# A decoder layer on one core: four retention batches unrolled, the first norms of self attention laid over them, two rings begun at other places

## The chip, the cores and the metric

The kernel runs on one core of a Trainium2 chip. The metric is the device time of one execution in microseconds (us). The core has a matrix engine (TensorE, PE in the profile), three engines for elementwise work (VectorE or DVE, ScalarE or ACT, GpSimd or POOL) and a queue that issues transfers (SyncE or SP). Each engine runs its own instruction stream in order; semaphores tie them together. PE's clock has two levels, 2.4 and 1.2 GHz, shown by the profile as a granted clock of 1.0 and 0.5.

## The reference, cut to what matters

Five stages follow one another for 16 batches of 128 tokens with 128 channels, then tokens are sorted by expert and run through eight expert MLPs:

```
x = layernorm(x + retention(x))            # 8 heads, decayed scores, rms norm, silu gate
x = layernorm(x + xattn(x, ctx)):
    x = ln1(x);  x = x + mha(x, x)         # mha holds attention (16 heads) and a gelu MLP
    x = ln2(x);  x = x + mha(x, ctx)
x = layernorm(x + experts(x))              # top-1 of 8 experts
```

`mha` norms its input once more without the affine part (`_ln`), makes q, k, v, softmax, values, an output projection, and then the MLP with its own norm.

## The kernel before

The work of a stage is cut by batch: a batch is one tile of 128 x 128 tokens by channels. Each engine runs a *slot* per batch index t, and a slot holds the operations of several batches at once, written `op(*at(k))` for batch t-k. So the order on an engine is written out by hand, and one can see it as a ring: after the last operation of slot t comes the first one of slot t+1. Where the ring begins (which operation stands first in the slot) changes nothing inside a long row of slots. It changes where the loop's branch falls, and where the slots of two stages are laid into each other.

`run_phases` drives an engine through the five phases: retention, `self_att`, `mlp1`, `cross_att`, `mlp2`. A phase has a number of slots written straight ("peel"), a hardware loop of two slots per turn up to batch 16, and a straight tail of `skew` slots that drains the pipeline. In that tail a table `lead` says how many slots of the *next* phase follow each slot: `lead = {1: 1}` means one next-phase slot after slot 17 (t - 16 = 1). mlp phases have a peel of 16, so they are written straight from end to end, and their table may hold negative keys. I call such a next-phase slot a lead slot and count them from 0.

What stands around the change, with the line numbers of the profile:

- Retention on PE: values and gate (L321), transposes of o (L359), scores (L339), transposes of y (L367), output projection `project_out` (L374), q and k (L313), weighted values (L350). On DVE: `rotate` (L481, L483), `gated_y` (L525), `decayed` (L498), `residual` (L532), statistics (L539, L545), `normed_o` (L517), `guarded` (L550), `normed` (L555). ACT transposes back `y_transposed` (L430). `gated_y` feeds L367, this L430, this L374, and this `residual` of the same DVE slot.
- Self attention on DVE: the first norms of a batch are `guarded` (L931), `statistics` (L917), `mean_and_variance` (L925), `centred` (L937), `normed` (L946, waits for a power on POOL, L1084), the second statistics (L954, L962), `second_guarded` (L968) and `second_normed` (L974, waits for L1090 on POOL). Then come `maximum` (L988, four per batch, waits for PE's scores L706), the maxima split in two (L995, L1000), `seeds_times_denominators` (L1008), `seeds_times_values` (L1015, waits for PE's L760), `divided` (L1022) and `residual` (L1030). PE's output projection L773 waits for `divided`.
- PE's first self attention scores (`scores` of batch 0, L706) reuse banks of retention, so they wait until DVE has done all four norm steps (up to L550) of retention's batch 15.
- mlp1: PE transposes the normed tile (L1181, waits for DVE's `normed` L1302), up (L1189), down (L1199); DVE adds the residual in `finished` (L1309). DVE's slot 4 of mlp1 also holds one large context operation (L468) and a copy (L1366).

## Time and profile before

| | |
|---|---|
| median of 3 runs | 641.97 us (639.85 to 674.87) |
| profiled execution | 639.85 us, span 638.1 us |
| PE busy | 527.6 us (83%) |
| weight loads (PEld) | 386.6 us (61%) |
| DVE busy | 391.0 us (61%) |
| ACT busy | 325.9 us (51%) |
| POOL busy | 258.4 us (40%) |
| mean granted PE clock | 0.92 |

Retention takes the span from 4 to about 112 us, self attention to about 275, mlp1 to about 321, cross attention and mlp2 to about 520, sorting and experts the rest. Inside the stages the order is dense; the gaps stand where two stages meet. A row of the timeline gives start, duration, engine, line, operation, output<-input, shapes, and in brackets how long the engine sat idle before it and who ended that.

### The profile page before, as it was taken

Reading aid. Unit: us, or ns where it says so; the run is one execution under the profiler, and the core shown is the slowest. Engines: PE = TensorE matmul, PEld = TensorE weight load, DVE = VectorE, ACT = ScalarE, POOL = GpSimd, SP = SyncE. Lnnn points to the kernel's source line nnn. Section 1 sums busy time; section 2 is a strip of 40 time slices with the busy share of each in tenths; the row PEclk is TensorE's granted clock in tenths of the full one; section 3 lists DMA queues with packets and bytes.
Section 4 is the critical chain, followed back from the end, with each engine's and each line's share of the span. In section 5 each row is a group of like instructions: output and inputs, shape, how many; then the busy total and the mean of one; then the engine's idle time right before and its main releaser. Section 6 shows DMA issues by size and latency. Waiting matters only on the chain. (4 is left out here: it accounts for less than half of the span.)

```text
span 638.1 us, 19179 instructions
## 1 busy us (share of the span) xinstructions
PE 527.6 (83%) x6214; PEld 386.6 (61%) x6215; DVE 391.0 (61%) x1308; ACT 325.9 (51%) x851; POOL 258.4 (40%) x405
## 2 busy tenths in 40 slices
PE   5888884899999999879799999999979950388881
PEld 2344442677776677578667777777768940166661
DVE  2878886467667667667335766675456760056662
ACT  3555662546655656567435666656647730143330
POOL 1365554334444344467311232222124627225554
PEclk9998997899999999999859999999979975599995
DMA  8300069100000000000000000000000001220000
GB/s 216 94 9 12 12 154 316 49 3 2 3 3 3 0 1 1 2 2 2 2 2 2 3 3 3 3 0 0 2 2 2 2 1 46 56 65 20 19 17 9
DMA packets 18047, 18.18 MB, mean 28 GB/s; under 512 B 5006, under 2 KB 14991, under 8 KB 17819
## 3 DMA queue, kind: packets, MB, share of 16 engines
q1 hardware_dynamic: 16731, 15.20, 8.3%
q0 software_dynamic: 1248, 2.11, 1.0%
q8 instruction: 38, 0.62, 0.4%
q14 instruction: 30, 0.25, 0.1%
HBM read 15.19 MB, written 4.08 MB: 30 GB/s over the span
## 5 line engine op out<-in xcount | busy, mean ns | idle before, releaser
L988 DVE TENSOR_REDUCE mx<-bank 128x4 f32<-128x512 f32 (+1 forms) x128 | 65.9, 578 | 34.1 <-PE bank L706 34.0
L859 ACT ACTIVATE arena<-bank 128x512 f32<-128x512 f32 (+1 forms) x128 | 67.3, 595 | 6.7 <-PE bank L736 6.7
L1090 POOL TENSOR_TENSOR rs<-ve,mhalf 128x1 f32<-128x1 f32 x32 | 22.0, 688 | 97.2 <-DVE ve L968 97.2
L1104 POOL TENSOR_SCALAR_AFFINE_SELECT arena<-arena 128x512 f32<-128x512 f32 x64 | 38.8, 641 | 29.8 <-PE bank L760 22.5
L706 PEld LDWEIGHTS bank<-kT,qT 32*128 32x128 f32 x1024 | 33.3, 194 | 20.4 <-issue 18.0
L716 PEld LDWEIGHTS bank<-qT,kT 32*128 32x128 f32 (+1 forms) x1024 | 30.6, 167 | 20.1 <-DVE mx L988 18.8
L706 PE MATMUL bank<-kT,qT 32*128 32x128 f32 (+1 forms) x1024 | 38.7, 289 | 2.9 <-ACT arena L859 2.7
L716 PE MATMUL bank<-qT,kT 32*128 32x128 f32 (+1 forms) x1024 | 37.5, 284 | 3.9 <-DVE mx L988 3.9
L1022 DVE SCALAR_TENSOR_TENSOR oN<-twice,o 128x512 f32<-128x512 f32 x32 | 22.4, 698 | 29.8 <-PE bank L773 29.6
L760 PEld LDWEIGHTS bank<-arena,vv 128*32 128x32 f32 (+1 forms) x1024 | 28.4, 112 | 15.5 <-issue 11.1
L1699 POOL DMA_INDIRECT out<-yo,number x23 | 23.8, 1034 | 33.2 <-DVE yo L1674 30.7
L865 ACT ACTIVATE lnD<-bank 128x512 f32<-128x512 f32 x32 | 19.1, 597 | 34.8 <-PE bank L747 33.5
L747 PE MATMUL bank<-arena,ones 128*32 128x512 f32 (+1 forms) x256 | 35.0, 619 | 2.2 <-ACT arena L859 2.2
L760 PE MATMUL bank<-arena,vv 128*32 128x128 f32 (+1 forms) x1024 | 35.1, 279 | 1.4 <-issue 1.0
L1610 ACT ACTIVATE arena<-bank 128x352 f32<-128x352 f32 x23 | 10.7, 464 | 44.5 <-PE bank L1573 44.5
L585 POOL TENSOR_TENSOR arena<-arena,mhalf 128x8 f32<-128x8 f32 x16 | 26.3, 1643 | 15.5 <-DVE arena L510 15.5
L1015 DVE SCALAR_TENSOR_TENSOR o<-bank,seed 128x512 f32<-128x512 f32 x32 | 22.1, 690 | 16.5 <-ACT seed L872 7.4
L827 ACT ACTIVATE qT<-bank 128x512 f32<-128x512 f32 x32 | 19.1, 597 | 23.2 <-PE bank L677 22.9
L1572 PE MATMUL bank<-egu,arena 128*128 x46 | 21.1, 542 | 10.4 <-DVE arena L1637 9.8
L1565 PE MATMUL bank<-ident,arena 128*128 128x128 f32 x23 | 6.7, 293 | 27.6 <-DVE arena L1631 27.6
L1096 POOL TENSOR_TENSOR r<-xa,a2li1b 128x128 f32<-128x128 f32 x16 | 7.8, 488 | 53.1 <-DVE xo L1030 53.1
L1377 POOL TENSOR_TENSOR m_rs<-m_ve,mhalf 128x1 f32<-128x1 f32 x32 | 18.6, 582 | 24.5 <-DVE m_ve L1296 23.1
(201 smaller groups left out, 1436.2 us busy)
## 6 DMA issues: line engine op xcount, KB each, us to landing
egu<-in_egu SPq DMA_DIRECT2D x1, 2816.0 KB, 12.1
sorted_x<-in_blank_rows SPq DMA_DIRECT2D x1, 1483.5 KB, 7.0
arena<-sorted_x SPq DMA_DIRECT2D x23, 64.5 KB, 1.9
xT<-in_xT SPq DMA_DIRECT2D x16, 64.0 KB, 2.0
edn<-in_edn SPq DMA_DIRECT2D x2, 512.0 KB, 14.1
a1li<-in_a_li SPq DMA_DIRECT2D x3, 256.0 KB, 3.0
a2li<-in_a_li SPq DMA_DIRECT2D x3, 256.0 KB, 3.9
decay<-in_decay SPq DMA_DIRECT2D x1, 512.0 KB, 4.6
```

Source lines behind the costliest of these rows:

```text
L585: pool.tensor_tensor(rrs[p][:, :], rms[p][:, :], mhalf[:, :], ALU.pow).then_inc(R["rs"].sem, 1)
L706: last = pe.matmul(bS[g][:, hg * TK:(hg + 1) * TK], qT[p][rows_of(g), hg * S:(hg + 1) * S], kT[p][rows_of(g), hg * TK:(hg + 1) * TK], star ...
L716: pe.matmul(bS[g][0:TK, hg * S:(hg + 1) * S], kT[p][rows_of(g), hg * TK:(hg + 1) * TK], qT[p][rows_of(g), hg * S:(hg + 1) * S], start=(hg ...
L747: last = pe.matmul(bD[rows_of(g), :], ones[0:TK, 0:32], E[p][0:TK, g, :], start=True, stop=True)
L760: last = pe.matmul(bO[rows_of(g), hg * S:(hg + 1) * S], vv[p][0:TK, h * AD:(h + 1) * AD], weights[0:TK, g, hg * S:(hg + 1) * S], start=Tru ...
L859: act.activation(E[p][0:TK, g, :], bS[g][0:TK, :], ACT.Exp).then_inc(P["ex"].sem, 1)
L988: dve.tensor_reduce(mx[p][:, g, :], bS[g][:, 0:HG * TK].rearrange("p (h t) -> p h t", h=HG), AX.X, ALU.max, negate=True).then_inc(P["max"] ...
L1015: dve.scalar_tensor_tensor(o1[:, :], bO[:, :], -1.0, seed[:, :], ALU.mult, ALU.mult).then_inc(P["o1"].sem, 1)
L1022: dve.scalar_tensor_tensor(oN[:, :], twice[:, :], -2.0, o1[:, :], ALU.add, ALU.mult).then_inc(P["on"].sem, 1)
L1090: pool.tensor_tensor(rs2[p][:, :], ve2[p][:, :], mhalf[:, 0:1], ALU.pow).then_inc(P["xp"].sem, 1)
L1104: pool.affine_select(EM[:, g, :].rearrange("p (h s) -> p h s", h=HG), E[p][:, g, :].rearrange("p (h s) -> p h s", h=HG), [[0, HG], [-1, S] ...
L1699: pool.indirect_dma_start(out.rearrange("b s c -> (b s) c"), bass.IndirectOffsetOnAxis(ap=number[p][:, :], axis=0), yo[p][:, :], None, bou ...
```

## The change

Four edits:

1. `run_phases` reads `unrolled_from`; for retention it is 12. The loop covers slots 6 to 11, and slots 12 to 19 are straight. Lead slots may now follow slots 12 to 15 too.
2. Self attention's DVE ring begins eight operations earlier: `maximum` to `low_part` stand first in the slot, with a batch offset one larger.
3. Retention's GpSimd ring begins at `gate`, with its offset one larger.
4. The lead tables of retention (all engines) and of mlp1 (DVE and GpSimd) are new.

```diff
-        if phase["peel"] < B:
-            with eng.Fori(phase["peel"] // 2, B // 2) as i:
+        unrolled = phase.get("unrolled_from", B)
+        if phase["peel"] < unrolled:
+            with eng.Fori(phase["peel"] // 2, unrolled // 2) as i:
                 slot(batch_at(i * 2, 0))
                 slot(batch_at(i * 2 + 1, 1))
-        for t in range(B, B + phase["skew"][name]):
+        for t in range(unrolled, B + phase["skew"][name]):
...
             def slot(at):
+                gate(*at(1))
                 inverse_rms(*at(2))
                 inverse_deviation(*at(3))
-                gate(*at(0))
...
                     if self_attention:
+                        maximum(*at(5), 0)
+                        maximum(*at(5), 1)
+                        maximum(*at(5), 2)
+                        maximum(*at(5), 3)
+                        second_guarded(*at(3))
+                        divided(*at(7))
+                        high_part(*at(5))
+                        low_part(*at(5))
                         residual(*at(7))
...
                         seeds_times_values(*at(6))
-                        maximum(*at(4), 0)
-                        maximum(*at(4), 1)
-                        maximum(*at(4), 2)
-                        maximum(*at(4), 3)
-                        second_guarded(*at(2))
-                        divided(*at(6))
-                        high_part(*at(4))
-                        low_part(*at(4))
...
-        retention["lead"] = {"tensor": {2: 1, 3: 1}, "scalar": {2: 1, 3: 1}, "vector": {0: 2, 1: 2}, "gpsimd": {1: 2}}
+        retention["unrolled_from"] = 12
+        retention["lead"] = {"tensor": {1: 1, 2: 1, 3: 1}, "scalar": {1: 2}, "vector": {-4: 1, -3: 1, -2: 1, -1: 1, 0: 1},
+                             "gpsimd": {-2: 1, -1: 1, 0: 1}}
...
-                        "vector": {-3: 1, -2: 1, -1: 1, 0: 1, 2: 1, 4: 1}, "gpsimd": {-1: 1, 0: 1, 1: 1, 3: 1, 4: 1}}
+                        "vector": {-5: 1, -4: 1, -3: 1, 0: 1, 2: 1, 4: 1}, "gpsimd": {-3: 1, 0: 1, 1: 1, 3: 1, 4: 1}}
```

**Place A, PE where retention ends.** Before, PE's order from the last weighted values of retention (L350) to the first scores of self attention (L706) is:

```order
L350 MATMUL bank<-arena 32x128 x8
L359 MATMUL bank<-ident,arena 128x128 x2
L367 MATMUL bank<-ident,arena 128x128 x2
L374 MATMUL bank<-wo,arena 128x128 x2
L664 MATMUL bank<-ident,nat 128x128
L367 MATMUL bank<-ident,arena 128x128 x2
L374 MATMUL bank<-wo,arena 128x128 x2
L677 MATMUL bank<-xnT,a1wq 128x128 x4
L686 MATMUL bank<-ynT,a1wk 128x128 x4
L696 MATMUL bank<-a1wv,ynT 128x512
L664 MATMUL bank<-ident,nat 128x128
L706 MATMUL bank<-kT,qT 128x128 x16
```

In the changed kernel, whose line numbers are one higher, it is:

```order
L351 MATMUL bank<-arena 32x128 x8
L665 MATMUL bank<-ident,nat 128x128
L360 MATMUL bank<-ident,arena 128x128 x2
L368 MATMUL bank<-ident,arena 128x128 x2
L375 MATMUL bank<-wo,arena 128x128 x2
L678 MATMUL bank<-xnT,a1wq 128x128 x4
L687 MATMUL bank<-ynT,a1wk 128x128 x4
L697 MATMUL bank<-a1wv,ynT 128x512
L665 MATMUL bank<-ident,nat 128x128
L368 MATMUL bank<-ident,arena 128x128 x2
L375 MATMUL bank<-wo,arena 128x128 x2
L707 MATMUL bank<-kT,qT 128x128 x16
```

The projections of self attention's batch 0 (and the transpose of batch 1) now stand ahead of retention's last transposes and last output projection.

**Place B, DVE where self attention ends.** Before, the last two `divided` (L1022) on DVE and what stands around them:

```order
L1015 SCALAR_TENSOR_TENSOR o<-bank,seed 128x512
L1022 SCALAR_TENSOR_TENSOR oN<-twice,o 128x512
L1283 BN_STATS m_st<-xo 128x6
L1302 TENSOR_SCALAR m_nat<-xo,m_mv,m_rs 128x128
L1290 BN_AGGR m_mv<-m_st 128x2
L1296 TENSOR_SCALAR m_ve<-m_mv 128x1
L468 TENSOR_TENSOR ctxn<-x,crs 77x1024
L1366 COPY x<-token 128x16
L1030 TENSOR_TENSOR xo<-bank,r 128x128
```

In the changed kernel the same rows, from the `seeds_times_values` of batch 15 on:

```order
L1016 SCALAR_TENSOR_TENSOR o<-bank,seed 128x512
L1284 BN_STATS m_st<-xo 128x6
L1303 TENSOR_SCALAR m_nat<-xo,m_mv,m_rs 128x128
L1291 BN_AGGR m_mv<-m_st 128x2
L1297 TENSOR_SCALAR m_ve<-m_mv 128x1
L469 TENSOR_TENSOR ctxn<-x,crs 77x1024
L1367 COPY x<-token 128x16
L1023 SCALAR_TENSOR_TENSOR oN<-twice,o 128x512
L1031 TENSOR_TENSOR xo<-bank,r 128x128
```

The lead slot of mlp1 keeps its place after the slot, but the slot now ends at `seeds_times_values`, so the lead slot stands between that and `divided`.

**Place C, DVE where retention ends.** Before, the tail slot 17 of retention ends at L550, and two lead slots of self attention stand between it and the next `gated_y` (L525). Rows 2 to 9 are the first of the two; the second reads alike, with L974 in it:

```order
L550 TENSOR_SCALAR r_ve<-r_mv 128x1
L931 TENSOR_SCALAR ve<-mv 128x1
L917 BN_STATS st<-x 128x6
L925 BN_AGGR mv<-st 128x2
L937 SCALAR_TENSOR_TENSOR lnt<-x,mv,a1g 128x128
L946 SCALAR_TENSOR_TENSOR xa<-lnt,rs,a1b 128x128
L954 BN_STATS st<-xa 128x6
L962 BN_AGGR mv<-st 128x2
L968 TENSOR_SCALAR ve<-mv 128x1
```

In the changed kernel that first group stands after slot 14, ahead of the `rotate` (L482, L484) of slot 15, and slot 17 is followed by slot 18 at once:

```order
L551 TENSOR_SCALAR r_ve<-r_mv 128x1
L932 TENSOR_SCALAR ve<-mv 128x1
L918 BN_STATS st<-x 128x6
L926 BN_AGGR mv<-st 128x2
L938 SCALAR_TENSOR_TENSOR lnt<-x,mv,a1g 128x128
L947 SCALAR_TENSOR_TENSOR xa<-lnt,rs,a1b 128x128
L955 BN_STATS st<-xa 128x6
L963 BN_AGGR mv<-st 128x2
L482 TENSOR_TENSOR arena<-bank,cos_t 128x256
L484 TENSOR_TENSOR arena<-bank,sin_t 128x256
```

The second group stands after slot 15, and a third, which before came after all of retention, after slot 16.

## Rows read from the trace of the kernel before

**Rows 1.** Windows view: stretch, its length, busy us by engine, PEclk, DMA

```profile
66.00:96.00 30.00, 26.23 (x202) 13.66 (x198) 25.89 (x82) 18.98 (x66) 17.29 (x17) 1.00 0.38 89
96.10:109.60 13.50, 4.94 (x35) 2.49 (x35) 9.96 (x41) 2.42 (x7) 7.43 (x9) 0.74 0.98 338
```

**Rows 2.** Windows view: three stretches at PE's clock changes

```profile
303.94:307.35 3.41, 1.20 (x11) 1.04 (x10) 2.83 (x11) 1.14 (x4) 1.80 (x5) 1.00 0.01 2
307.35:310.76 3.41, 3.41 (x17) 3.27 (x18) 0.00 (x0) 1.30 (x5) 0.19 (x1) 0.50 0.00 0
...
321.00:338.07 17.07, 16.63 (x149) 11.97 (x149) 5.97 (x23) 7.10 (x13) 2.35 (x5) 0.50 0.01 3
```

**Rows 3.** Groups by line, DVE in 66 to 96 us: one line's waits

```profile
L532 DVE TENSOR_TENSOR zt<-bank,xin 128x128 f32<-128x128 f32 x6 | 1.8, 292 | 1.8 <-PE bank L374 1.7
```

**Rows 4.** Timeline of DVE: a loop turn in retention

```profile
75.24 0.15 DVE L550 TENSOR_SCALAR r_ve<-r_mv 128x1 f32<-128x1 f32 x1
75.51 0.42 DVE L481 TENSOR_TENSOR arena<-bank,cos_t 128x256 f32<-128x256 f32 x1
```

**Rows 5.** Timeline of DVE: the tail of retention

```profile
104.62 0.14 DVE L931 TENSOR_SCALAR ve<-mv 128x1 f32<-128x1 f32 x1
...
109.65 0.43 DVE L525 TENSOR_TENSOR arena<-arena 128x256 f32<-128x256 f32 x1
...
112.55 0.29 DVE L532 TENSOR_TENSOR zt<-bank,xin 128x128 f32<-128x128 f32 x1 [2.22 <-PE bank L374]
...
113.64 0.15 DVE L550 TENSOR_SCALAR r_ve<-r_mv 128x1 f32<-128x1 f32 x1
```

**Rows 6.** Timeline of PE: from retention into self attention

```profile
108.47 0.45 PE L664 MATMUL bank<-ident,nat 128*128 128x128 f32 x1 [5.28 <-DVE nat L974]
...
112.30 1.91 PE L677 MATMUL bank<-xnT,a1wq 128*128 128x128 f32 x8
...
117.15 1.17 PE L706 MATMUL bank<-kT,qT 32*128 32x128 f32 x32
118.26 1.16 PE L677 MATMUL bank<-xnT,a1wq 128*128 128x128 f32 x8
```

**Rows 7.** Timeline of DVE: the end of self attention

```profile
261.49 2.48 DVE L988 TENSOR_REDUCE mx<-bank 128x4 f32<-128x512 f32 x4 [0.58 <-PE bank L706]
...
268.87 1.05 DVE L1022 SCALAR_TENSOR_TENSOR oN<-twice,o 128x512 f32<-128x512 f32 x1
269.84 0.28 DVE L1283 BATCH_NORM_STATS2 m_st<-xo 128x6 f32<-128x128 f32 x1
...
274.67 0.29 DVE L1283 BATCH_NORM_STATS2 m_st<-xo 128x6 f32<-128x128 f32 x1
...
275.63 1.22 DVE L468 TENSOR_TENSOR ctxn<-x,crs 77x1024 f32<-77x1024 f32 x1
```

**Rows 8.** Timeline of PE: the end of self attention

```profile
274.81 1.16 PE L773 MATMUL bank<-a1li,oN 128*128 128x128 f32 x8 [2.00 <-DVE oN L1022]
```

**Rows 9.** Timeline of PE: from mlp1 into cross attention

```profile
302.80 0.30 PE L1181 MATMUL bank<-ident,m_nat 128*128 128x128 f32 x1 [1.32 <-DVE m_nat L1302]
...
307.26 0.37 PE L1181 MATMUL bank<-ident,m_nat 128*128 128x128 f32 x1 [2.21 <-DVE m_nat L1302]
...
307.89 2.00 PE L1189 MATMUL bank<-n3T,a1li 128*128 128x128 f32 x8
309.68 1.59 PE L1199 MATMUL bank<-a1li,arena 128*128 128x128 f32 x8
311.10 1.06 PE L1189 MATMUL bank<-n3T,a1li 128*128 128x128 f32 x8
```

**Rows 10.** Timeline of DVE: norms in mlp1, and one wait for POOL

```profile
292.12 0.56 DVE L1302 TENSOR_SCALAR m_nat<-xo,m_mv,m_rs 128x128 f32<-128x128 f32 x1
...
296.12 0.34 DVE L1302 TENSOR_SCALAR m_nat<-xo,m_mv,m_rs 128x128 f32<-128x128 f32 x1
...
304.09 0.35 DVE L946 SCALAR_TENSOR_TENSOR xa<-lnt,rs,a2b 128x128 f32<-128x128 f32 x1 [1.15 <-POOL r L1389]
```

## Prediction

> **What bounds the kernel now.** I first read the windows view by stage, then the timeline of each engine where two stages meet. In the middle of retention DVE is busy 25.89 of 30 us and PE 26.23 [rows 1]: both are near their limit, and DVE waits for PE's L374 only 1.8 us in 6 slots, 0.3 each [rows 3]. In the tail, 96.1 to 109.6 us, PE works 4.94 of 13.5 us and its granted clock is 0.74 [rows 1]. The reason stands in the DVE timeline: from 104.62 to 109.65 us it runs two lead slots of self attention, and only then `gated_y` of retention's last batch [rows 5], for which all PE work behind it waits; PE sat idle 5.28 us before L664 [rows 6]. After that PE runs the projections of batch 0 at half clock (1.91 us for eight matmuls at 112.30, 1.16 at 118.26) and starts the first scores at 117.15 [rows 6]. The middle of self attention is bound by PE. At its end PE waits 2.00 us for `divided` [rows 8]. mlp1 is bound by PE too, until DVE's lead slots of cross attention open gaps of 1.32 and 2.21 us [rows 9]; behind the second the clock fell for 3.41 us, and further on for 17.07 us [rows 2]. The change touches exactly these three seams, so I cost each of them.
>
> **Seam 1, retention into self attention.** (a) Two loop turns go. Across one, L481 starts 0.27 us after L550 [rows 4], of which I put 0.2 down to the turn: -0.3 for both together, hidden or not. (b) Five lead slots now stand behind DVE slots 12 to 16. The first two hold three statistics instructions, about 0.5 us, and mostly go into the 0.3 us per slot that DVE waits anyway: +0.2. Each of the other three is a full group. Two of them took 104.62 to 109.65, so 2.5 us each [rows 5]. DVE can hide 0.3 of each; beside retention, POOL has its own power ahead of those that the second and third group wait for, which I put at 0.3 more for these. So 2.2 + 2.5 + 2.7. With (a) DVE is 7.3 us late at slot 17, less about 0.6 that the first two lead slots took behind slot 16 before: 6.7. (c) Slot 17 is now followed by slot 18 at once. The last `gated_y` stood at 109.65; it moves by +6.7, by -5.0 for the two groups ahead of it, and by -0.3 for L374 at full clock: to 111.0, 1.35 us *later* than before. So the 5 us stall is not removed, it is spread over three slots, and the third group, which before lay beside PE's projections, costs something for the first time. (d) The gain is on PE (place A): after the output projection of batch 14, PE runs q, k, v of batch 0 and the transpose of batch 1. Slot 17 begins at about 107.4, its L374 ends some 2.1 us later (109.65 to 112.55 was 2.9 at half clock [rows 5]). The projections take 3.6 us at full clock (1.16 for q [rows 6], the others alike), so PE is through at 113.0, while DVE finishes slots 17 and 18. (e) But ACT now has `tokens(1)` and `values(0)` ahead of `y_transposed(15)`, and PE the same work ahead of L367 and L374. From 113.0 on the chain is, as an estimate: ACT about 1.4 us with the small transposes, L374 0.7, DVE's `residual` to L550. That last piece runs from 112.55 to about 113.8 [rows 5], 1.25 us. The first scores wait for it: 116.4, against 117.15. That is -0.7 us with PE at full clock. At half clock the three projections cost 0.85 more each (1.91 against 1.16 is 0.75, v somewhat more), +1.8 us. PE idles about 2 us after each full group, and a stretch with 1.20 us of PE work in 3.41 was followed by the low clock [rows 2], so either is open. I take +0.5 between them; bounds -2 and +4 (half clock already under slots 15 to 17).
>
> The timeline shows for (b) `normed` L1302 at 0.56 us where a POOL instruction starts with it and 0.34 where it does not [rows 10]. The Trainium skill ("SBUF — State Buffer", practical consequences) says that a DVE instruction with two SBUF inputs or in a two-port mode and a GpSimd one that reads SBUF lock each other out for a whole instruction. By it, groups laid beside retention's POOL work would each cost about 0.2 us more, and the sum would be 0.6 us higher.
>
> **Seam 2, self attention into mlp1.** The new begin of the ring changes this seam (place B). A lead slot of mlp1 stood behind `divided` and ahead of `residual`, where DVE waited for PE anyway. Now it stands behind `seeds_times_values`. Such a lead slot is 0.96 us (274.67 to 275.63 [rows 7]). Slot 19: it stands ahead of the last maxima, which waited 0.58 us [rows 7]: +0.4, and PE's scores by key wait for these maxima. Slot 20: it was behind `divided` (268.87, then 269.84 [rows 7]) and is now ahead of it; L773 had hardly any slack there: +0.5 on top. Slot 21: lead slot 4 also has the context operation of 1.22 us and a copy, together 274.67 to 276.9, 2.3 us [rows 7], and all of it is now ahead of the last `divided`, for which PE waited 2.00 us already [rows 8]: +2.3. PE works in order, so every transpose and up-projection of mlp1 is behind this L773, and from there mlp1 is bound by PE: nothing gives it back. Sum +3.2, I take 3.1. PE's gap grows from 2.00 to above 4 us, twice the gap of 2.21 that the low clock followed [rows 2, 9]. Part of that lies beside ACT's table load for gelu. The cost is between 0 and one stretch of 3.41 us at half clock, 1.7: I take 0.7. In the loop of self attention the turn now falls ahead of the maxima, which wait about half a microsecond ([rows 7] has 0.58), more than the 0.2 of a turn: nothing.
>
> **Seam 3, mlp1 into cross attention.** Lead slots 0 to 2 of DVE come two slots earlier, lead slot 0 of POOL too. The gap of 1.32 us before L1181 [rows 9] moves with lead slot 2 and does not go; as its mlp slot now still has statistics of its own, +0.2. But between it and lead slot 3 DVE has two slots to catch up, and the `normed` of lead slot 3 no longer waits 1.15 us for POOL [rows 10], since POOL is not held by the power that waited for DVE. The gap of 2.21 shrinks to about 1.3: -0.9. With it the low clock behind it should go: L1189 took 2.00 and L1199 1.59 where 1.06 is the rule [rows 9], together -1.5. Sum -2.2; bounds 0 and -3. Nothing else moves: cross attention, mlp2 and the experts keep their order. Retention's GpSimd ring has the same cyclic order as before; nothing.
>
> **Sum.** +0.5 + 3.1 + 0.7 - 2.2 = +2.1 us on the profiled execution of 639.85 us (span 638.1, 1.75 around it): 642. The median of the runs shown is 2.1 us above that execution, and the run of 674.87 is too far off to compare with. I put the time at **643 us**.
>
> **The rivals.**
> - *The long low stretch goes (faster).* The 17.07 us at half clock at the start of cross attention hold 16.63 us of PE work [rows 2]; half of that, 8.3 us, is the most they cost. Where they begin is not tied to an instruction, and the change moves everything ahead of them by microseconds. If they shrink to one stretch of 3.41, the cost falls by 6 to 7: 636. Against: the gap ahead of it keeps its length. 0.20.
> - *The clock stays low behind the new gap (slower).* Seam 2 opens PE's longest gap of any stage bound by PE. If the low clock then lasts as long as in cross attention, mlp1 loses 6 to 8 us on top, and seam 1 at half clock 1.3 more: 651 to 653. It decides against me once it lasts longer than two stretches. Against: behind the 2.21 us gap it lasted one stretch. 0.15.
> - *The spreading pays in full.* If PE, not DVE, is what limits retention's last slots, groups laid there cost nothing, DVE reaches slot 18 some 5 us earlier, seam 1 is worth -5 and the time is 637. PE's 26.23 busy us of 30 speak for it, DVE's 25.89 and the 0.3 us of wait per slot against [rows 1, 3]. 0.10.
> - *Seam 2 costs nothing*, because L773 of the last batch is late for another reason: -3, 640. The order rows and the wait of 2.00 speak against it. This lies within my own case's width.
>
> **How the numbers follow.** My own case, 0.55, reaches from 638 to 648: its bounds are -2 and +4 for seam 1, 0 and +1.7 for the clock at seam 2, 0 and -3 for seam 3, not all at once. With the faster rivals down to 633 and the slower one up to 652, about 0.2 is left out. 2% of 641.97 is 12.8 us (about what a measurement can tell from no change). Faster than 629 needs two faster rivals at once: 0.04. Slower than 654.8 needs the slower rival and the upper bound of seam 1: 0.06. Same: 0.90.
>
> **What would show it.** Seam 1: DVE's L551 groups followed by L932, three times 2.5 us; last L526 near 111 us; first L707 within 2 us of 117. If it is at 113, the third rival is right. Seam 2: L1023 of batch 15 directly behind L1367, PE idle above 4 us before L774 (its L773), where it was 2.00. If the distance from first scores to the end of self attention is unchanged, I am wrong there. Seam 3: no wait of L947 for POOL above 0.5 us, PE gaps of about 1.4 before L1182 twice, no low clock next to them. And the list of low stretches tells the two clock rivals.

## The result, and the profile after

| | before | after |
|---|---|---|
| median | 646.72 us of 12 runs (639.41 to 674.87) | 650.5 us of 12 runs (646.79 to 672.96) |
| profiled execution, span | 639.85 us, 638.1 | 649.68 us, 647.8 |
| ratio of the runs | 1 | 1.0122 (1.0097 to 1.0147) |
| mean granted PE clock | 0.92 | 0.911 |

The change made the kernel 1.2% slower, some 8 us, where my sum had 2.1. (In this ratio and in those below the executions that the clock disturbed are left out, and which of `before` that takes away differs from round to round, so the plain medians differ by less, 3.8 us here, and ratios compare within one table only.)

**Seam 1 after.** The timeline of DVE of the changed kernel (rows are start, duration, engine, line, operation and the idle time before it; lines are one higher than before):

```profile
92.08 0.14 DVE L932 TENSOR_SCALAR ve<-mv 128x1 f32<-128x1 f32 x1
...
93.36 0.35 DVE L947 SCALAR_TENSOR_TENSOR xa<-lnt,rs,a1b 128x128 f32<-128x128 f32 x1 [0.62 <-POOL rs L1085]
...
94.40 0.42 DVE L482 TENSOR_TENSOR arena<-bank,cos_t 128x256 f32<-128x256 f32 x1
...
99.35 0.14 DVE L969 TENSOR_SCALAR ve<-mv 128x1 f32<-128x1 f32 x1
...
102.20 0.43 DVE L526 TENSOR_TENSOR arena<-arena 128x256 f32<-128x256 f32 x1
...
106.48 0.14 DVE L969 TENSOR_SCALAR ve<-mv 128x1 f32<-128x1 f32 x1
...
109.38 0.43 DVE L526 TENSOR_TENSOR arena<-arena 128x256 f32<-128x256 f32 x1
...
113.73 0.42 DVE L526 TENSOR_TENSOR arena<-arena 128x256 f32<-128x256 f32 x1
...
118.86 0.29 DVE L533 TENSOR_TENSOR zt<-bank,xin 128x128 f32<-128x128 f32 x1 [3.92 <-PE bank L375]
```

The three full groups take 92.08 to 94.40, 99.35 to 102.20 and 106.48 to 109.38: 2.3, 2.85 and 2.9 us. The last `gated_y` stands at 113.73; before it stood at 109.65 [rows 5]. This profile was 1.4 us late before the change could act (the first line of the table below), so the change moved it 2.7 us. The `gated_y` one batch earlier, at 109.38 here, stood before at

```profile
100.85 0.43 DVE L525 TENSOR_TENSOR arena<-arena 128x256 f32<-128x256 f32 x1
```

which is 7.1 us later by the same count. PE's timeline of the changed kernel:

```profile
102.68 0.69 PE L368 MATMUL bank<-ident,arena 128*128 128x128 f32 x2 [2.18 <-DVE arena L526]
...
109.86 0.69 PE L368 MATMUL bank<-ident,arena 128*128 128x128 f32 x2 [2.60 <-DVE arena L526]
...
112.04 1.92 PE L678 MATMUL bank<-xnT,a1wq 128*128 128x128 f32 x8
113.75 1.91 PE L687 MATMUL bank<-ynT,a1wk 128*128 128x128 f32 x8
...
118.11 0.71 PE L375 MATMUL bank<-wo,arena 128*128 128x128 f32 x4 [1.09 <-ACT arena L431]
120.46 1.17 PE L707 MATMUL bank<-kT,qT 32*128 32x128 f32 x32 [1.64 <-DVE r_ve L551]
```

The one gap of 5.28 us [rows 6] has become gaps of 2.18 and 2.60 in the slots before, and the projections still run at half clock (q and k 1.9 us each, as q in [rows 6]).

**Seam 2 after.** DVE, then PE, of the changed kernel:

```profile
280.75 0.69 DVE L1016 SCALAR_TENSOR_TENSOR o<-bank,seed 128x512 f32<-128x512 f32 x1 [0.74 <-issue]
...
282.31 1.22 DVE L469 TENSOR_TENSOR ctxn<-x,crs 77x1024 f32<-77x1024 f32 x1
283.57 0.18 DVE L1367 COPY x<-token 128x16 int32<-128x16 int32 x1
283.68 0.69 DVE L1023 SCALAR_TENSOR_TENSOR oN<-twice,o 128x512 f32<-128x512 f32 x1
```

```profile
269.22 1.90 PE L717 MATMUL bank<-qT,kT 32*128 32x128 f32 x32 [2.13 <-DVE mx L989]
...
277.92 1.16 PE L774 MATMUL bank<-a1li,oN 128*128 128x128 f32 x8 [0.99 <-DVE oN L1023]
...
284.43 2.08 PE L774 MATMUL bank<-a1li,oN 128*128 128x128 f32 x8 [3.79 <-DVE oN L1023]
286.29 0.42 PE L1182 MATMUL bank<-ident,m_nat 128*128 128x128 f32 x1
286.51 1.91 PE L1190 MATMUL bank<-n3T,a1li 128*128 128x128 f32 x8
```

The gap ahead of the last output projection is 3.79 us where it was 2.00 [rows 8], the lead slot with the context operation stands ahead of L1023, and PE runs the projection and what follows at half clock.

**Seam 3 after.** PE of the changed kernel:

```profile
309.97 0.30 PE L1182 MATMUL bank<-ident,m_nat 128*128 128x128 f32 x1 [1.65 <-DVE m_nat L1303]
...
317.60 0.30 PE L1182 MATMUL bank<-ident,m_nat 128*128 128x128 f32 x1 [1.67 <-DVE m_nat L1303]
...
319.12 1.06 PE L1200 MATMUL bank<-a1li,arena 128*128 128x128 f32 x8
```

Two gaps, 1.65 and 1.67 us in place of 1.32 and 2.21 [rows 9], and full clock behind them. The windows view of the changed kernel over three of its stretches of low clock (columns as in [rows 1]):

```profile
129.60:136.40 6.80, 6.48 (x52) 5.51 (x56) 4.16 (x13) 1.96 (x5) 2.90 (x6) 0.50 0.01 2
283.20:290.00 6.80, 5.57 (x26) 5.58 (x27) 2.21 (x8) 3.22 (x7) 2.48 (x4) 0.50 0.00 0
...
327.60:348.10 20.50, 18.91 (x182) 13.86 (x182) 7.76 (x29) 7.09 (x13) 2.34 (x5) 0.50 0.01 2
```

**Where the time went.** I cut each profile at the starts of PE rows that every kernel has: the output projection of retention's batch 7, the first and the last scores of self attention, its last output projection, the first scores of cross attention and its last output projection. In us:

| stretch | before | after | difference |
|---|---|---|---|
| to batch 7's output projection | 67.96 | 69.37 | +1.4 |
| to the first scores (seam 1) | 49.19 | 51.09 | +1.9 |
| self attention to the last scores | 143.11 | 144.47 | +1.4 |
| to its last output projection (seam 2) | 14.55 | 19.50 | +4.95 |
| mlp1 to cross attention's first scores (seam 3) | 42.13 | 41.42 | -0.7 |
| cross attention | 159.88 | 160.90 | +1.0 |
| mlp2 and experts | 147.85 | 147.65 | -0.2 |

The sum is +9.7, the difference of the two profiled executions. The first line is not the change's: over 18 profiles of kernels with the same start it lies between 67.3 and 70.7 without following the change.

### The profile page after: what moved, and what is told of

Its sections match the earlier page's. It is cut to its first block and busy times, and to the rows that moved or that the text cites. A ratio compares the mean times of both kernels' runs of the same rounds, so it can differ in the third digit from the quotient of the medians.

```text
span 647.8 us, 19087 instructions
## 1 busy us (share of the span) xinstructions
PE 534.7 (83%) x6214; PEld 392.0 (61%) x6215; DVE 389.9 (60%) x1308; ACT 325.8 (50%) x851; POOL 258.6 (40%) x405
## 5 line engine op out<-in xcount | busy, mean ns | idle before, releaser
L860 ACT ACTIVATE arena<-bank 128x512 f32<-128x512 f32 (+1 forms) x128 | 67.3, 595 | 7.4 <-PE bank L737 7.4
L717 PEld LDWEIGHTS bank<-qT,kT 32*128 32x128 f32 (+1 forms) x1024 | 32.0, 173 | 20.9 <-DVE mx L989 19.4
L717 PE MATMUL bank<-qT,kT 32*128 32x128 f32 (+1 forms) x1024 | 39.1, 292 | 4.4 <-DVE mx L989 4.4
L1023 DVE SCALAR_TENSOR_TENSOR oN<-twice,o 128x512 f32<-128x512 f32 x32 | 22.5, 703 | 29.9 <-PE bank L774 29.9
```

The source lines that it names most:

```text
L717: pe.matmul(bS[g][0:TK, hg * S:(hg + 1) * S], kT[p][rows_of(g), hg * TK:(hg + 1) * TK], qT[p][rows_of(g), hg * S:(hg + 1) * S], start=(hg ...
L860: act.activation(E[p][0:TK, g, :], bS[g][0:TK, :], ACT.Exp).then_inc(P["ex"].sem, 1)
L1023: dve.scalar_tensor_tensor(oN[:, :], twice[:, :], -2.0, o1[:, :], ALU.add, ALU.mult).then_inc(P["on"].sem, 1)
```

## The experiments

### First: parts of the change alone

`a_seam2_old`, the changed kernel with seam 2's order undone (DVE's slots 17 and up as before):

```diff
-                        maximum(*at(5), 0)
+                        t, _ = at(0)
+                        ending = isinstance(t, int) and t >= 17
+                        if not ending or t == 17:
+                            maximum(*at(5), 0)
...
                         seeds_times_values(*at(6))
+                        if ending:
+                            maximum(*at(4), 0)
...
```

> The changed kernel, but from slot 17 of self attention on, DVE's slot has its operations in the order of before, so that mlp1's lead slots stand behind divided again and ahead of residual. Theory A (the new begin of DVE's ring costs seam 2): the waits of PE before its last output projections go back to about 2.0 us, no low clock there, and the time falls by 5 to 6 us against the changed kernel, to a ratio of about 1.002 to 1.004 against before. Theory B (what was lost lies in retention's tail, the lead slots that now stand behind slots 14 to 16): less than 1.5 us of change, the ratio stays near 1.010.

`b_ring`, the kernel before with the new begin of DVE's ring, and `b_mlp1lead`, the kernel before with mlp1's new lead table:

```diff
                     if self_attention:
+                        maximum(*at(5), 0)
...
+                        low_part(*at(5))
                         residual(*at(7))
...
-                        maximum(*at(4), 0)
...
-                        low_part(*at(4))
```

```diff
-                        "vector": {-3: 1, -2: 1, -1: 1, 0: 1, 2: 1, 4: 1}, "gpsimd": {-1: 1, 0: 1, 1: 1, 3: 1, 4: 1}}
+                        "vector": {-5: 1, -4: 1, -3: 1, 0: 1, 2: 1, 4: 1}, "gpsimd": {-3: 1, 0: 1, 1: 1, 3: 1, 4: 1}}
```

> The kernel before with the second edit alone: self attention's DVE ring begins at maximum, all lead tables and the loop as before. Theory A: the last two divided of self attention come behind a lead slot each, the last one behind the context operation too; +3.4 us by order, and 0 to 3 us more by the low clock behind longer gaps: ratio 1.005 to 1.010. Theory B: the ring's begin changes nothing by itself, ratio 1.000 to 1.002.

> The kernel before with mlp1's new lead table alone (seam 3). Theory A: the gap of 2.21 us before the transpose falls to about 1.7, no wait for GpSimd at the second group's normed, and the stretch at half clock behind it goes: -2 us, ratio 0.997. Rival: the gap moves and nothing is saved, 1.000, since the next wait for the first maxima of cross attention ends where DVE ends.

`a_fill2`, the changed kernel with matmuls on the identity in PE's gaps of seam 2. `fill` is used by all that follow:

```diff
+        def fill(pe, at, calls, dst):
+            t, _ = at(0)
+            for _ in range(calls.get(t, 0) if isinstance(t, int) else 0):
+                pe.matmul(dst, ident[:, :], ident[:, :], start=True, stop=True)
...
+                        fill(pe, at, {17: 6}, bK[:, 0:128])
                         scores_by_key(*at(2))
                         transpose_maxima(*at(2))
+                        fill(pe, at, {18: 3, 19: 12}, bK[:, 0:128])
                         project_out(*at(4))
```

> The changed kernel with 21 matmuls of the identity by itself added on PE where self attention ends (6 ahead of the last scores by key, 3 and 12 ahead of the last two output projections), into free columns of a bank that nobody reads; the result is not changed. They fill PE's waits of 2.13, 0.99 and 3.79 us. Theory C (half of what was lost at this seam is the clock, not the order): no half clock between 265 and 290 us, -2.5 us against the changed kernel, ratio about 1.008. Theory D (the order alone): no gain, or a loss of the time by which the added matmuls overrun the gaps, 0 to +1 us.

In the tables "low clock" is the length of the stretch at half clock that begins near the start of cross attention, in the profiled execution.

| kernel | median (runs) us | ratio to before | seam 2 | seam 3 | cross | low clock in cross |
|---|---|---|---|---|---|---|
| before (profile shown) | 648.95 (11) | 1 | 14.55 | 42.13 | 159.9 | 17.1 |
| `a_seam2_old` | 651.6 (6) | 1.0051 (0.9962 to 1.014) | 14.19 | 40.22 | 171.3 | 44.4 |
| `b_ring` | 664.7 (6) | not given | 18.28 | 41.94 | 181.3 | 61.4 |
| `b_mlp1lead` | 659.5 (6) | 1.0232 (1.0153 to 1.031) | 14.55 | 40.36 | 185.9 | 75.1 |
| `a_fill2` | 659.5 (6) | 1.0152 (1.0046 to 1.0258) | 17.91 | 40.23 | 178.7 | 54.6 |

The times say little: the 5 to 6 us that `a_seam2_old` should have gained do not show, and `b_mlp1lead`, which I expected to be faster, came out 2.3% slower. (`before` ran from 640.87 to 674.04 in the same round, `b_mlp1lead` from 656.6 to 666.0.) The profiles say why. The windows view of `b_mlp1lead`:

```profile
312.00:319.00 7.00, 5.52 (x62) 4.17 (x61) 2.59 (x12) 3.64 (x10) 2.85 (x6) 1.00 0.00 0
319.30:394.40 75.10, 73.63 (x657) 54.28 (x658) 26.14 (x90) 26.75 (x54) 10.33 (x21) 0.50 0.01 2
394.40:420.00 25.60, 25.60 (x429) 18.99 (x432) 17.56 (x57) 15.62 (x34) 6.73 (x14) 1.00 0.01 3
```

In cross attention the low clock lasted 75.1 us, against 17.07 in [rows 2], and cross attention took 26 us longer. In code that no edit touches, this one stretch outweighs everything the change does. None of the six executions of `b_mlp1lead` was among the short ones of `before`, so what lies ahead of the stretch may help to set its length; that stays open. Stage by stage the profiles are clear, though. Seam 2 is back at 14.2 with the old order. The lead table takes mlp1 with seam 3 from 42.1 to 40.4. And `a_fill2` separates order from clock: with full clock, which the kernel before has there too, the seam takes 17.91, so the order alone costs 3.36 us, and the clock the other 1.6 of the 4.95.

### Second: filling the first gap of cross attention

`b_warm` and `a_warm` are before and after with one edit; `a_warm_s2old` is `a_seam2_old` with it:

```diff
                         weighted_values(*at(2))
+                        fill(pe, at, {1: 6}, bO[:, 0:128])
                         scores_by_key(*at(1))
```

`a_warm_all` is `a_warm` with the fillings of `a_fill2`, and in retention:

```diff
                 scores(*at(2))
+                t, _ = at(0)
+                if isinstance(t, int) and t >= 17:
+                    wait(pe, R["rope"], B - 1, 2)
+                fill(pe, at, {17: 7, 18: 8}, bQK[:, 0:128])
                 transpose_y(*at(4))
```

> The kernel before, with six more matmuls of 128x128 (0.27 us each, on the identity, their result unused) on PE in the first slots of cross attention, where PE waits about 1.8 us for the maxima ahead of L716 while the low clock lasts. Theory C (the half-clock stretch at the start of cross attention hangs on this gap, and its length, 17 us in one profile and 41 to 75 us in others, is what makes executions differ): the stretch is gone or 3 to 7 us long, a profile of 632 to 635 us, and the runs of this kernel lie within 3 us of each other. Rival D (the length of the stretch has nothing to do with the gap): it stays 17 us or more, the times are 640 to 675 as before.

> The changed kernel with the same six matmuls at the start of cross attention. Theory C, and the sum from the two profiles (seam 1 +1.9, low clock behind the first scores +1.5, seam 2 +6.2, seam 3 -1.9): 7.5 to 9 us above the kernel before with the same addition, so 640 to 644. Rival E (the change costs only what its order costs, +2.1, and the rest of the measured +8 was the low stretch of cross attention being longer by chance): 1 to 3 us above it.

> The changed kernel with the six matmuls, and from slot 17 of self attention on, DVE's slot is written in the old order, so that the lead slots of mlp1 again stand behind `divided` (the slots before keep the new ring). Theory A (seam 2 carries +6.2 us, 3.35 of it order and 2.85 clock): 5.5 to 6.5 us below the changed kernel with the six matmuls. Rival B (seam 2's order is hidden behind something else, and the loss comes from seam 1): less than 2 us below.

> The changed kernel with the six matmuls at cross attention, and more of them in the gaps of the two other seams: 7 and 8 in PE's slots 17 and 18 of retention ahead of L368, 6 ahead of self attention's last scores by key, 3 and 12 ahead of its last two output projections. The order on every engine stays. If the clock's part is 0.8 to 2.7 at seam 1 (half-clock projections and the stretch behind the first scores) and 2.85 at seam 2: 4 to 6 us below the changed kernel with six matmuls alone. If the low clock at these seams does not hang on the gaps: no more than 1 us below, or slower, as added matmuls then only delay.

| kernel | median (range, runs) us | ratio to before | seam 1 | seam 2 | cross | low clock in cross |
|---|---|---|---|---|---|---|
| before | 651.59 (638.75 to 675.04, 23) | 1 | | | | |
| `b_warm` | 645.97 (635.17 to 670.49, 12) | 0.9938 (0.9899 to 0.9977) | 49.3 | 14.55 | 156.5 | 6.8 |
| `a_warm` | 653.61 (651.8 to 672.79, 6) | 1.0199 (1.013 to 1.0269) | 50.8 | 19.50 | 165.4 | 27.3 |
| `a_warm_s2old` | 651.25 (649.59 to 655.58, 6) | 1.0165 (1.0088 to 1.0242) | 51.0 | 14.20 | 175.1 | 44.4 |
| `a_warm_all` | 648.95 (638.8 to 671.97, 12) | 1.0011 (0.9939 to 1.0083) | 49.8 | 17.91 | 167.1 | 30.7 |

A miss, in the main: three profiles still have the long stretch, and `b_warm` still spreads from 635 to 670 us. `a_warm_s2old` came out 2.4 us under `a_warm`, not the 5.5 to 6.5 expected, with a low stretch that was 17 us longer. PE's timeline of `b_warm` (whose lines are five higher than before, so `project_v` is L701) shows where it now begins:

```profile
329.15 1.05 PE L701 MATMUL bank<-a2wv,cnT 64*77 64x512 f32 x2 [1.62 <-ACT qT L833]
330.14 1.57 PE L711 MATMUL bank<-kT,qT 32*128 32x77 f32 x32
331.64 1.94 PE L752 MATMUL bank<-arena,ones 77*32 77x512 f32 x8
```

There is a second gap, 1.62 us ahead of `project_v` one slot later, and the clock falls 1.1 to 2.1 us behind it in the four profiles. In the kernel before PE is already at half clock there, comes later and waits only 0.44 us, so the gap looked like nothing. The parts at seams 1 and 2 came out. PE's timeline of `a_warm_all` (`project_out` is L783, the filling L149):

```profile
113.72 1.06 PE L687 MATMUL bank<-xnT,a1wq 128*128 128x128 f32 x8
114.62 1.06 PE L696 MATMUL bank<-ynT,a1wk 128*128 128x128 f32 x8
...
120.43 1.17 PE L716 MATMUL bank<-kT,qT 32*128 32x128 f32 x32 [1.64 <-DVE r_ve L560]
...
278.44 2.95 PE L149 MATMUL bank<-ident 128*128 128x128 f32 x24
282.30 1.16 PE L783 MATMUL bank<-a1li,oN 128*128 128x128 f32 x8 [0.92 <-DVE oN L1035]
283.30 0.27 PE L1194 MATMUL bank<-ident,m_nat 128*128 128x128 f32 x1
283.40 1.06 PE L1202 MATMUL bank<-n3T,a1li 128*128 128x128 f32 x8
```

With the gaps filled, the projections take 1.06 us instead of 1.9, and seam 1 takes 49.8 us. That is 1.3 us under the 51.1 of the changed kernel and 0.6 over the 49.2 of the kernel before. The 0.6 is not what the order alone costs, for the 49.2 hold half clock too: the fourth round below brings the kernel before to 47.36 with its own tail filled, 2.4 us less. So the order costs 1.9 us where both are at half clock and up to 2.4 with both filled, where the added matmuls may have a share.

### Third: filling both gaps

```diff
+                        t, _ = at(0)
+                        if isinstance(t, int) and t == 2:
+                            after(pe, 0, freed["bD"])
+                        fill(pe, at, {2: 6}, bD[:, 0:128])
                         project_v(*at(1))
                         scores(*at(1))
...
+                        fill(pe, at, {1: 6}, bO[:, 0:128])
                         scores_by_key(*at(1))
```

`b_warm2` and `a_warm2` are before and after with this, `b_warm2_s3` is `b_warm2` with mlp1's new table, and `a_warm2_seam1` is `a_warm2` with mlp1's old table and seam 2's old order, so seam 1 alone.

> The kernel before with six added matmuls ahead of cross attention's first scores by key and six more one slot later ahead of its project_v (L696 of before), where the earlier profiles with the first six alone show PE idle for 1.62 us with the low clock beginning 1 to 3 us behind it. Theory C2 (each PE gap of about 1.7 us in this stretch can bring the low clock, the second as well as the first): no low clock between the first scores and the last output projection of cross attention, that stretch 152 to 155 us long (159.9 in the kernel before, 156.5 with the first gap filled and 6.8 us of low clock), runs of 632 to 638 us with none above 645. Rival D (the low clock there does not hang on gaps): the same two or three groups of times about 10 us apart as before.

> The same with mlp1's new lead table, seam 3 of the change alone. From the last output projection of self attention to the first scores of cross attention the kernel before takes 42.1 us, and the two runs with the new table and no low clock there took 40.2 to 40.4: so 1.8 us less in that stretch, and 1.5 to 2 us less than the kernel with the twelve matmuls alone. Rival: the gain at the seam is used up by a longer low clock in cross attention, and the times are the same or higher, as in the run of the lead table alone.

> The changed kernel with the twelve matmuls in cross attention. If the cross attention stretch is now free of low clock in both kernels, the distance to the kernel before with the same twelve is the change's own: +1.8 at seam 1, 0 to +1.3 for the clock behind the first scores, +4.95 at seam 2, -0.7 in mlp1 with its low clock: +6 to +8 us. If the order alone counted (my prediction's sum), +2 us.

> The twelve matmuls and seam 1's part of the change alone (retention unrolled from slot 12, its lead tables, GpSimd's ring, DVE's ring until slot 16; seam 2 and mlp1 as before). From the output projection of retention's batch 7 to the first scores: 51.0 us against 49.2 in the kernel before, +1.8; behind it 0 to +1.3 of low clock; nothing else: 2 to 3 us slower than the kernel before with the twelve. Rival (spreading pays by itself, and the loss is seam 2's alone): equal or faster.

| kernel | median (range, runs) us | ratio to before | seam 1 | seam 2 | cross |
|---|---|---|---|---|---|
| before | 649.07 (638.39 to 675.66, 24) | 1 | | | |
| `b_warm2` | 634.53 (631.57 to 636.65, 6) | 0.9861 (0.9809 to 0.9914) | 49.35 | 14.55 | 153.4 |
| `b_warm2_s3` | 634.64 (630.69 to 635.81, 6) | 0.9868 (0.9817 to 0.9919) | 48.96 | 14.55 | 153.4 |
| `a_warm2` | 642.47 (641.42 to 644.67, 12) | 1.0025 (1.0004 to 1.0046) | 50.95 | 19.50 | 155.2 |
| `a_warm2_seam1` | 636.26 (634.32 to 641.71, 12) | 0.9939 (0.99 to 0.9978) | 51.02 | 14.19 | 153.4 |

This is the base the case needed. The spread of 37 us shrinks to 5, the median falls by 14.5 us, and in the windows view of `b_warm2` PE is at full clock and busy from the second filling on:

```profile
320.30:330.30 10.00, 9.52 (x133) 8.54 (x133) 4.64 (x18) 5.15 (x10) 2.35 (x5) 1.00 0.01 2
330.00:380.00 50.00, 49.31 (x843) 36.46 (x843) 32.59 (x106) 32.44 (x67) 12.37 (x25) 1.00 0.01 3
```

On it the whole change costs 642.47 - 634.53 = 7.9 us, 1.25%, with ranges that do not touch. That is close to the 1.0122 of the result, so that loss was not the luck of a long stretch. Seam 1 alone is 1.7 us slower in the median, with ranges that overlap, and 1.7 us longer in the stage (51.02 against 49.35). mlp1's table gives its 1.4 to 1.8 us in the stage (41.98 against 43.37 here, 40.36 against 42.13 above), but in the median nothing that six runs can show. Each of these pairs also has one low stretch fewer with the new table, so the stage's gain is not the order's alone.

### Fourth: what was still open

`b_warm2_ring` is `b_warm2` with the edit of `b_ring`. `b_second` has the second filling only. `s1_dve` is `a_warm2_seam1` with two tables taken back:

```diff
-        retention["lead"] = {"tensor": {1: 1, 2: 1, 3: 1}, "scalar": {1: 2}, "vector": {-4: 1, -3: 1, -2: 1, -1: 1, 0: 1},
+        retention["lead"] = {"tensor": {2: 1, 3: 1}, "scalar": {2: 1, 3: 1}, "vector": {-4: 1, -3: 1, -2: 1, -1: 1, 0: 1},
```

`best1` is `b_warm2_s3` with retention's tail filled:

```diff
+                t, _ = at(0)
+                if isinstance(t, int) and t >= 17:
+                    wait(pe, R["rope"], B - 1, 2)
+                fill(pe, at, {18: 4, 19: 4}, bQK[:, 0:128])
                 transpose_y(*at(4))
...
                 weighted_values(*at(2))
+                fill(pe, at, {18: 18}, bQK[:, 0:128])
```

> The kernel before with the twelve matmuls in cross attention, and DVE's ring of self attention begun at the maxima as in the change; everything else old. My theory of seam 2 (three lead slots of mlp1 now stand ahead of the maxima and of `divided`: 0.4, 0.5 and 2.3 us, and the low clock behind the longer gap): from the last scores to the last output projection of self attention 18 to 19.5 us against 14.55, and the kernel 3.5 to 5.5 us slower than the one with the twelve matmuls alone (634.5), so 638 to 640. Rival (the ring costs something only together with seam 1's tables): under 1 us.

> Seam 1's part of the change with the twelve matmuls, but TensorE's and ScalarE's lead tables of retention are the old ones, so PE's projections of self attention's batch 0 stand again behind retention's last output projection. By the terms of my sum, DVE's spreading alone moves the last gated_y 1.35 us later (measured in the change: 2.7), and PE's new order gives 2 us at full clock (0.9 at half). So the first scores come 1.4 to 2.7 us later than in the kernel before, and 0 to 2 us later than with the whole of seam 1. Rival (PE's and ScalarE's new order is what delays the end of retention, since L367 and L374 of the last batch now wait behind the projections): first scores earlier than with the whole of seam 1, by 1 us or more.

> The kernel before with only the second six of the twelve matmuls, those ahead of project_v one slot later; the gap of 1.78 us ahead of the first scores by key stays. With only the first six the low clock began behind the second gap, and times of 635 to 670 were seen. Theory (either gap alone suffices to bring the low clock): a stretch of 17 us or more beginning at 320 to 322 us in the profile, times again in groups from 638 to 675. Rival (only the second gap keeps the clock low, the first brings one short stretch): low clock of 3 to 7 us there, times of 634 to 640 without the high groups.

> Before with the twelve matmuls and mlp1's new lead table, and 4, 18 and 4 more matmuls in the gaps of 1.15, 5.28 and 1.21 us that PE has at retention's end. If the low clock of 13.7 us there hangs on these gaps: PE's output projection and the three projections of batch 0 take 0.7 and 1.1 us in place of 1.2 and 1.9, the first scores come 2 to 2.5 us earlier (from the output projection of batch 7: 46.7 to 47.2 us against 49.2), and the kernel takes 630 to 632 us in the median. If not, or if the added matmuls delay the tail: 634 to 636.

| kernel | median (range, runs) us | ratio to before | seam 1 | seam 2 | cross |
|---|---|---|---|---|---|
| before | 650.69 (641.39 to 675.31, 11) | 1 | | | |
| `b_warm2_ring` | 637.59 (634.36 to 640.42, 6) | 0.986 (0.9775 to 0.9946) | 48.98 | 18.28 | 153.4 |
| `s1_dve` | 637.34 (635.29 to 638.8, 6) | 0.986 (0.9783 to 0.9938) | 51.62 | 14.19 | 153.4 |
| `b_second` | 637.16 (635.42 to 640.25, 6) | 0.986 (0.9781 to 0.9939) | 49.20 | 14.55 | 157.4 |
| `best1` | 633.54 (627.0 to 635.31, 6) | 0.9785 (0.9697 to 0.9872) | 47.36 | 14.54 | 155.2 |

*Ring alone:* seam 2 grows by 3.73 us in an otherwise old kernel, as expected, so in the stage the rival is out. The median is 3.1 us above `b_warm2`, a little under the 3.5 I gave as the least, but `b_warm2` ran in the round before, where the kernel before had a median 1.6 us lower, and the ranges overlap; how much of the 3.1 is the ring's the medians do not tell. *DVE's spreading alone:* seam 1 takes 51.62, +2.4 over before; with PE's and ScalarE's new order it is 51.02. The timeline of PE of `s1_dve` shows the old order behind the later tail:

```profile
112.37 0.69 PE L373 MATMUL bank<-ident,arena 128*128 128x128 f32 x2 [1.75 <-DVE arena L531]
113.53 1.22 PE L380 MATMUL bank<-wo,arena 128*128 128x128 f32 x4 [0.47 <-ACT arena L436]
114.55 1.91 PE L683 MATMUL bank<-xnT,a1wq 128*128 128x128 f32 x8
...
119.17 1.17 PE L712 MATMUL bank<-kT,qT 32*128 32x128 f32 x32 [0.20 <-issue]
```

So moving PE's projections forward gives back 0.6 of the 2.4 us that the spread costs, if that: the low clock in this tail lasted one stretch of 3.4 us longer than in `a_warm2_seam1`, and no run parts the two. *The second gap alone:* my theory that either gap suffices fell. `b_second`, PE's timeline (`project_v` is L701):

```profile
321.35 1.11 PE L721 MATMUL bank<-qT,kT 32*77 32x128 f32 x32 [1.77 <-DVE mx L998]
...
329.51 2.85 PE L148 MATMUL bank<-ident 128*128 128x128 f32 x12
332.29 1.39 PE L701 MATMUL bank<-a2wv,cnT 64*77 64x512 f32 x2
333.62 1.13 PE L711 MATMUL bank<-kT,qT 32*128 32x77 f32 x32
```

The first gap brings the low clock, but with the second one filled it ends at 333.0 us, after 10.2 us; none of the six executions went above 641. With the first filled and the second open it went to 670 (`b_warm`). So the second gap is the one that matters for the long stretch. *Retention's tail:* the filling there works, PE's timeline of `best1`:

```profile
103.17 4.18 PE L148 MATMUL bank<-ident 128*128 128x128 f32 x36
108.62 0.30 PE L674 MATMUL bank<-ident,nat 128*128 128x128 f32 x1 [1.26 <-DVE nat L989]
...
111.74 1.06 PE L687 MATMUL bank<-xnT,a1wq 128*128 128x128 f32 x8
...
115.70 1.17 PE L716 MATMUL bank<-kT,qT 32*128 32x128 f32 x32 [0.17 <-issue]
```

The projections run at full clock and seam 1 is 47.36 us, 1.8 under before, somewhat short of the 2 to 2.5 expected. The median of 633.54 is 1 us under those of `b_warm2` and `b_warm2_s3` from the round before, within their ranges. It is the lowest median of the study; the ratio puts it 2.15% under before.

## Why the prediction was wrong

The range of 633 to 652 held the median of 650.5, but by luck: my own case ended at 648, and what lay above was there for a slower rival that did not come about as written. The value of 643 and its reason did not hold. What failed is the price of PE's half clock, at seam 1, behind it and at seam 2, and with it step (c) of seam 1.

- **Seam 1, the groups: right.** 2.2, 2.5 and 2.7 us of delay were forecast for the three groups, each 0.3 shorter than the group itself because DVE waits that long anyway. The groups measured 2.3, 2.85 and 2.9, and `s1_dve` shows that they cost and do not hide, and the rival of spreading that pays in full is out (first scores at 120.46, not 113). DVE was 7.1 us late in slot 17, against 6.7.
- **Seam 1, steps (c) and (e): mis-sized.** Step (c) put the last `gated_y` 1.35 us later; it came 2.7 us later. Of the 1.3 us between, 0.4 are the 7.1, and 0.9 are slot 17: I had made it 0.3 shorter, with PE at full clock, but PE was at half clock (its L375 took 1.22 us) and the slot took 0.6 longer. Step (e) then took +0.5, between -0.7 at full clock and +1.8 at half clock. Measured are +1.9 at half clock and +0.6 with the projections at full clock (`a_warm_all`). The full-clock end was too good mostly by what step (c) lacked, and the choice between the ends was wrong: my own terms had PE idling after each group, and [rows 2] already showed low clock behind such idling. There was no row for full clock. That +1.8 met +1.9 is in part luck: step (c) was short by 1.3, and the piece from the last `gated_y` to the first scores, 7.5 us before and 6.7 after, came out 1.2 better than the +0.45 that the half-clock end gave it.
- **Behind the first scores: not priced.** Low clock lasted 6.8 us instead of one stretch of 3.4, and self attention took 144.47 instead of 143.11. No single pair tells how much of it is the change's: `b_warm2`, with old seams, also took 144.38, and `b_warm2_s3`, without low clock there, 141.61. Over all 18 profiles it leans one way. The nine kernels with the new seam 1 all had 6.8 us of low clock there, and this part took 144.3 us on average; of the nine with the old one two had 6.8, six 3.4 and one none, and the average is 143.2. A stretch of 3.4 us costs 1.3 to 1.5 here.
- **Seam 2, the order: right.** 3.1 forecast, 3.36 measured at full clock. The clock was mis-sized: 0.7 taken of at most 1.7. Measured are 1.6 us up to the last output projection, since the gap of 2.13 us at 269 got a stretch of its own, and 1.2 in mlp1 behind it (41.42 against 40.2 to 40.4 in the five kernels that had the new table and no low clock there): 2.8 together. My upper bound allowed a single stretch for two gaps.
- **Seam 3: right, with some luck.** -2.2 forecast; the new table with full clock behind it gives 42.13 - 40.24 = -1.9. The second gap only came down to 1.67, not to 1.3, and DVE no longer waits for POOL. That the low clock goes with the gap was no certainty: with the old table (gap of 2.2 to 2.3 us) it stood behind the gap in five of eight profiles, with the new one (1.66 or 1.67 us) in two of ten.
- **The rivals.** Neither clock rival came out as written. The long stretch neither went nor moved to mlp1. It stayed where it was, +1.0 us in this pair, and by the times and mean clocks of the executions that were not profiled, its length differs from one to the next by more than the whole change is worth. I had made my sum against one execution and taken its 17.07 us for a property of the kernel.
- **The rule on the shared port.** The rule of the Trainium skill ("SBUF — State Buffer", practical consequences) would have made the groups beside retention's POOL work 0.6 us longer in all. They came out at 8.1 us together, where my delays of 7.4 with the hidden 0.3 each make 8.3, so there is no room for it. L938, which runs beside one of POOL's powers in each group, takes 0.32 to 0.35 us there; its shortest in the whole changed kernel is 0.32. What the rows name in the groups is plain waiting for POOL's result, 0.62 us in the first group. No run tests the port by itself.

By terms: forecast +0.5, +3.1, +0.7, -2.2. Measured +1.9, +3.4, +2.8, -1.9; to that come +1.4 behind the first scores, +1.0 in cross attention, +1.2 at the start and the end, together 9.8 with rounding. Most of what was missing is clock, and on the clean base the change still costs 7.9 us. The three parts alone (+1.7, +3.1, +0.1) make 4.9 of it, by medians of overlapping ranges. The profile of `a_warm2` shows 1.2 us more at seam 2 than that of `b_warm2_ring`: the gap of 2.1 us ahead of the last scores by key has a low stretch behind it in all three profiles of the whole change where it is not filled and in neither of the ring alone, which can be the other parts' doing or chance. Around the end of cross attention `a_warm2` has about 1 us more than `b_warm2`; the rest is open.

## What to carry to other kernels

Price a PE gap near a stage's start at its length, and as a second case at its length plus the half-clock work behind it; when the mechanism allows both clocks, look for rows that tell which and do not take the middle. Carry the clock through every step: a slot that PE runs at half clock is itself longer. When the times of one kernel differ by 5% between executions, list the stretches of low clock first, find the gaps that lie ahead of and inside the long one, and fill them with idle matmuls: here twelve matmuls of 0.27 us each took 14.5 us off the median and the spread from 37 to 5 us, and only then did plain medians show a change of 1%. Laying work of the next stage into a stage whose engine has 0.3 us free per slot moves a stall, it does not remove it.

## What the runs showed of the hardware

The length of the low clock in cross attention, in profiles of kernels with the same code there or with one or both gaps filled, and what cross attention took. (Every one of them has a further 3.4 to 10.2 us of low clock around the last slots.)

| kernel | low clock, us | cross attention, us |
|---|---|---|
| `b_warm2` | 0 until its last slots | 153.4 |
| `b_warm` | 6.8 | 156.5 |
| `b_second` | 10.2 | 157.4 |
| before | 17.1 | 159.9 |
| after | 20.5 | 160.9 |
| `a_warm` | 27.3 | 165.4 |
| `a_warm_all` | 30.7 | 167.1 |
| `a_seam2_old` | 44.4 | 171.3 |
| `a_warm_s2old` | 44.4 | 175.1 |
| `a_fill2` | 54.6 | 178.7 |
| `b_ring` | 61.4 | 181.3 |
| `b_mlp1lead` | 75.1 | 185.9 |

I had not expected that PE stays at half clock while it is busy: 73.63 of 75.10 us in `b_mlp1lead`, before it returned to full clock with no change in the program. The Trainium skill ("TensorE: Matmul & The Clock Gate", What's actually happening) says that sustained activity releases the throttle. By that the stretch should have ended soon, and the trace does not agree. With both gaps filled the same slots stay at full clock: `b_warm2` was busy 49.31 of 50 us at 1.00. So the same code can run for tens of us at either level, and filling gaps of 1.8 and 1.6 us decides which. A gap does not bring the low clock each time: the one of 2.2 to 2.3 us at the end of mlp1 had it behind it in five profiles of eight.

The executions of before also fall, but for one of 658.1 us, into groups by their mean granted clock: 638 to 645 us at 0.91 to 0.925, 648 to 654 at 0.90 to 0.91, and 667 to 676 at 0.87 to 0.88. With both gaps filled all 12 executions of `a_warm2` lay within 3.3 us, at 0.922 to 0.928.
